# Starting the attention heads after seven of twelve projected pieces, and adding the low-rank output weights in the first program

### What does this kernel compute?

```python
q = x @ Wq + x @ q_A @ q_B            # x: layer norm of the residual; rank 16
k = x @ Wk + x @ k_A @ k_B
v = x @ Wv + x @ v_A @ v_B
...
q = _apply_rope(_rms_norm(q), cos, sin) * q_gain
k = _apply_rope(_rms_norm(k), cos, sin)
attn = softmax(where(causal, q @ k.T * HD ** -0.5, -inf))
y = attn @ v
vn = v / max(norm(v), 1e-12)
y_out = y - sum(y * vn) * vn
out = y_out @ Wproj + y_out @ p_A @ p_B
```

### What was edited?

Seven pieces are projected before the heads: the four of keys and values, then both query pieces of the first token tile and one of the second. The other five fill the steps 0 to 14; step 15 has no filling; six output blocks fill the steps 16 to 33. A product's eight blocks of three TensorE passes are dealt to steps as three, three and two, so that a product takes three steps where it took four. The low-rank part of the output weights is formed and added in the first program, and stored to DRAM, from where the second program loads the sum. Each key piece has its own buffer, and its squares go to a tile not yet used. The router's product is done for three token tiles ahead of the last layer norm, and for the last one behind it.

```diff
+ORDER = ((0, 0), (0, 1), (0, 2), (0, 3), (1, 0), (2, 0), (1, 1), (2, 1), (1, 2), (1, 3), (2, 2), (2, 3))
+AHEAD = 7
+FILLED = PIECES - AHEAD
+TAKEN = [3 * i + 3 for i in range(FILLED)]
+PIECE_SLOTS = {5: 5, 6: 9, 7: 13, 8: 19, 9: 25, 10: 31, 11: 37}
+ROWS_SLOTS = {8: 28, 9: 30, 10: 40, 11: 42, 12: 55, 13: 57}
+FILL_PARTS = (((0, 1), (2,)), ((3, 4), (5,)), ((6,), (7,)))
...
 # first program, TensorE
+                def low_products(n):
+                    if n == 0:
+                        pe.wait_ge(low_done, LOW_SPLIT)
+                    pe.wait_ge(biased, 4 * n + 4)
+                    for i in range(4):
+                        e = 4 * (n % 2) + i
+                        pe.matmul(bank[:, 4 * (n % 2) + i, :], p_s[0:3 * RANK, 0, e * P:(e + 1) * P],
+                                  p_s[0:3 * RANK, 1, (n // 2) * W:(n // 2 + 1) * W],
+                                  start=True, stop=True).then_inc(low_ready, 1)
...
                     g, h = divmod(w, 2)
+                    if h == 1 and 1 <= g <= 4:
+                        low_products(g - 1)
...
 # first program, VectorE
+                    if 1 <= g <= 4:
+                        dve.wait_ge(block_loaded, 16 * g)
+                        for i in range(4):
+                            n = 4 * (g - 1) + i
+                            dve.wait_ge(low_ready, n + 1)
+                            dve.tensor_tensor(w_block[:, i, :], w_block[:, i, :], bank[:, 4 * ((g - 1) % 2) + i, :],
+                                              ALU.add).then_inc(low_done, 1)
...
 # first program, GpSimd
+                for n in range(4):
+                    if n:
+                        pool.wait_ge(weff_stored, 16 * n)
+                    pool.dma_start(w_block[:, :, :], ins["attn_w"][6 + n].rearrange("p (b n) -> p b n", n=W)
+                                   ).then_inc(block_loaded, 16)
+                    pool.wait_ge(low_done, LOW_SPLIT + 4 * n + 4)
+                    pool.dma_start(weff[n].rearrange("p (b n) -> p b n", n=W), w_block[:, :, :]).then_inc(weff_stored, 16)
...
 # second program, TensorE ahead of the heads
-                for t in range(TB):
-                    project_low(0, t)
+                for i in range(TB):
+                    project_low(i)
                 project(1, 0, 0, DB, piece_bank(4))
-                project_low(1, 0)
...
-                project(2, 1, 0, DB, piece_bank(9))
-                project_low(2, 1)
-                turn_piece(7)
+                project_low(4)
+                project(2, 0, 0, DB, piece_bank(5))
+                project_low(5)
                 turn_piece(0)
-                pe.wait_ge(s["piece_out"], 2)
-                project(1, 2, 0, DB, piece_bank(6))
-                project_low(1, 2)
                 turn_piece(1)
+                pe.wait_ge(s["piece_copied"], 3)
+                project(1, 1, 0, DB, piece_bank(6))
+                project_low(6)
                 turn_piece(2)
                 turn_piece(3)
                 turn_piece(4)
...
 # second program, TensorE beside the heads
-                    o, e = st // 4, 2 * (st % 4) + part
+                    n, third = divmod(st if st < 3 * FILLED else st - 1, 3)
+                    if st == 3 * FILLED:
+                        return
+                    blocks_of = FILL_PARTS[third][part]
+                    for e in blocks_of:
+                        if n >= FILLED:
+                            output(n - FILLED, e, e + 1)
+                            continue
+                        i = AHEAD + n
+                        g, t = ORDER[i]
+                        if e == 0:
+                            pe.wait_ge(s["piece_copied"], i if n else TB)
+                        mm = project(g, t, e, e + 1, bank[:, FILL_BANK, :])
...
 # VectorE: the adds beside the heads are gone
-                def weights_add(i):
-                    w = 6 + i // 4
...
-                    dve.tensor_tensor(block, block, bank[:, Y_BANK, :], ALU.add).then_inc(s["ab_added"], 1)
...
+                    for w, turn in ((6, 10), (7, 12), (8, 16), (9, 18)):
+                        if st == turn:
+                            weights_lo(w)
...
 # behind the heads
                 output(7, 0, DB)
+                pe.wait_ge(d["xt_lo_done"], 6)
+                pe.wait_ge(d["rw_split"], 1)
+                route_rows(pe, bank[:, Y_BANK, :], F, 0, 3 * P)
                 turn_xn(3)
...
-                for e in range(DB):
-                    pe.matmul(bank[:, 6, :], rw_pair[:, e, :], xT_hi[:, e, :], start=e == 0, stop=False)
-                    mm = pe.matmul(bank[:, 6, :], rw_pair[:, e, :], xT_lo[:, e, :], start=False, stop=e == DB - 1)
-                mm.then_inc(s["logits_ready"], 1)
+                route_rows(pe, bank[:, LOGIT_BANK, :], F, 3 * P, T).then_inc(s["logits_ready"], 1)
```

More of the change, by code:

```diff
@@ L344, in _ @@
                         weights_lo(2 * g + 3)
+                    if g == 0:
+                        dve.tensor_copy(p_hi[0:3 * RANK, :, :], p_raw[0:3 * RANK, :, :]).then_inc(low_done, 1)
+                        dve.wait_ge(low_done, 1)
+                        for k in range(2):
+                            dve.scalar_tensor_tensor(p_s[0:3 * RANK, k, :], f32(p_hi[0:3 * RANK, k, :]),
+                                                     stack_mask[0:3 * RANK, k:k + 1], p_raw[0:3 * RANK, k, :],
+                                                     ALU.mult, ALU.add).then_inc(low_done, 1)
 H, HKV, HD = 16, 4, 64
@@ L363, with route_rows, attention @@
 MAXC = (2 * T - 16) // P + 16
[L365 to L370, removed]
+ORDER = ((0, 0), (0, 1), (0, 2), (0, 3), (1, 0), (2, 0), (1, 1), (2, 1), (1, 2), (1, 3), (2, 2), (2, 3))
[5 more added lines that the diff above has]
+FILL_PARTS = (((0, 1), (2,)), ((3, 4), (5,)), ((6,), (7,)))
+def route_rows(pe, out, F, first, last):
+    for e in range(DB):
+        w, rows = F["rw_pair"][:, e, :], slice(first, last)
+        pe.matmul(out[:, rows], w, F["xT_hi"][:, e, rows], start=e == 0, stop=False)
+        mm = pe.matmul(out[:, rows], w, F["xT_lo"][:, e, rows], start=False, stop=e == DB - 1)
+    return mm
+def attention(nc, m, ins, resid, QT, K, V, raw, s_sb, PT, at, kv_loaded, ident, y_dram, ln, d, F, weff, weff_stored):
     QT_hi, QT_lo = QT
@@ L472, in xt_bank, with heads, tile_of, last_of @@
                 return bank[:, n % 2, :]
[L473 to L490, removed]
+            return bank[:, 0 if n == 4 * TB - 1 else Y_BANK, :]
+        def heads(i):
+            return HKV if i < TB else 8
+        def tile_of(i):
+            return ORDER[i][1]
+        def last_of(t):
+            return ORDER.index((2, t))
+        def piece_row(i):
+            return key_piece[:, i, :] if i < TB else piece[:, (i - TB) % 3, :]
+        def by_heads(row, i):
+            return row[:, 0:heads(i) * HD].rearrange("p (h d) -> p h d", d=HD)
+        def half(row, i, k):
+            return by_heads(row, i)[:, :, k * 32:(k + 1) * 32]
+        def piece_bank(i):
+            return bank[:, (2, 3, 4, 5, 7, 6, 4)[i] if i < AHEAD else FILL_BANK, :]
+        def turn_bank(i):
+            return bank[:, i % 2 if i < 5 else Y_BANK, :]
         def keys_of(u):
@@ L506, in slot_read @@
                     return True
-            for t, at_slot in ROWS_SLOTS.items():
+            for n, at_slot in ROWS_SLOTS.items():
                 if at_slot == k:
-                    eng.wait_ge(s["xt_lo"], 2 * TB + 2 * t + 1)
+                    eng.wait_ge(s["xt_lo"], n + 1)
                     return True
@@ L583, in _, with root @@
                 pool.wait_ge(s["tab_loaded"], 64)
[L585 to L588, removed]
+                def root(i):
+                    n = heads(i)
+                    pool.wait_ge(s["piece_out"], i + 1)
+                    pool.tensor_scalar(ms[:, i % 3, 0:n], ms[:, i % 3, 0:n], 1.0 / HD, RMS_EPS,
                                        ALU.mult, ALU.add).then_inc(s["ms_done"], 1)
-                    pool.wait_ge(s["ms_done"], j + 1)
-                    pool.tensor_tensor(ms[:, j % 3, 0:n], ms[:, j % 3, 0:n],
+                    pool.wait_ge(s["ms_done"], i + 1)
+                    pool.tensor_tensor(ms[:, i % 3, 0:n], ms[:, i % 3, 0:n],
@@ L592, in root, with turn_by_sin @@
                                        consts[:, 1:2].to_broadcast([P, n]), ALU.pow).then_inc(s["rms_done"], 1)
-                def turn_by_sin(j):
-                    t, n = j % TB, heads(j)
-                    pool.wait_ge(s["normed"], j + 1)
+                def turn_by_sin(i):
+                    n = heads(i)
+                    pool.wait_ge(s["normed"], i + 1)
+                    if i >= 2:
+                        pool.wait_ge(s["rotated"], i - 1)
                     for k in range(2):
-                        pool.tensor_tensor(half(sq, j, 2, k), half(piece, j, 3, 1 - k),
-                                           sin[:, t, :].unsqueeze(1).to_broadcast([P, n, 32]),
```

(206 more changed lines are left out.)

226 lines of the change are left out of this document (82 added, 144 removed).

### Where does the old version spend its time?

One profiled execution on the slowest core, in us unless ns is written; L12 is line 12 of the kernel. 1 busy time (PEld: TensorE's weight loads), 2 busy tenths in 40 slices (PEclk: granted clock), 3 DMA queues, 4 the chain that ended last, 5 costly groups with the idle time before them and its releaser, 6 DMA issues. The chain is left out here.

```text
span 1489.3 us, 18128 instructions
## 1 busy us (share of the span) xinstructions
PE 1431.5 (96%) x6660; PEld 1165.8 (78%) x6660; DVE 846.5 (57%) x1231; ACT 527.7 (35%) x948; POOL 186.4 (13%) x254
## 2 busy tenths in 40 slices
PE   7999999999999999999999999688999899998998
PEld 6887888888888888888888888455778788877886
DVE  6454455554555455555545475666766576765655
ACT  3222322322232232223223223444443435665561
POOL 2000100000000000000000002522211013122032
PEclk9999999999999999999999999777999899999999
DMA  5222833333333333333332312110100456985765
GB/s 212 85 92 79 321 116 125 113 106 128 112 112 109 130 113 106 120 120 113 106 134 82 124 64 95 57 57 1 33 1 1 155 172 218 316 308 202 259 235 212
DMA packets 42301, 195.24 MB, mean 131 GB/s; under 512 B 5072, under 2 KB 5136, under 8 KB 31824
## 3 DMA queue, kind: packets, MB, share of 16 engines
q1 hardware_dynamic: 30080, 152.71, 29.3%
q0 software_dynamic: 8320, 27.57, 5.9%
q10 hardware_dynamic: 3840, 14.16, 2.4%
HBM read 178.16 MB, written 16.25 MB: 131 GB/s over the span
## 5 line engine op out<-in xcount | busy, mean ns | idle before, releaser
L32 PE MATMUL b_banks<-V_hi,b_PT_hi 128*128 128x512 f32 x512 | 205.6, 401 | 0.0
L32 PE MATMUL b_banks<-K_hi,QT_hi 128*128 128x512 f32 x512 | 200.0, 391 | 2.5 <-PEq L151 2.5
L34 PE MATMUL b_banks<-V_hi,b_PT_lo 128*128 128x512 f32 x512 | 200.2, 391 | 0.0
L34 PE MATMUL b_banks<-K_hi,QT_lo 128*128 128x512 f32 x512 | 199.9, 390 | 0.0
L33 PE MATMUL b_banks<-K_lo,QT_hi 128*128 128x512 f32 x512 | 199.7, 390 | 0.0
L33 PE MATMUL b_banks<-V_lo,b_PT_hi 128*128 128x512 f32 x512 | 199.6, 390 | 0.0
L971 ACT ACTIVATE b_PT_hi<-b_banks 128x512 fp32r<-128x512 f32 x64 | 38.3, 599 | 448.1 <-PE b_banks L684 448.1
L1200 DVE TENSOR_TENSOR b_scores<-b_banks,b_scores 128x512 f32<-128x512 f32 x64 | 44.2, 691 | 204.1 <-PE b_banks L34 204.1
L2163 DVE TENSOR_TENSOR e_lo<-e_raw,e_hi 128x1024 fp32r<-128x1024 f32 x80 | 95.1, 1230 | 39.6 <-ACT e_hi L1999 39.0
L32 PEld LDWEIGHTS b_banks<-K_hi,QT_hi 128*128 128x128 f32 x512 | 96.5, 188 | 22.9 <-issue 2.9
L34 PEld LDWEIGHTS b_banks<-V_hi,b_PT_lo 128*128 128x128 f32 x512 | 96.1, 188 | 21.0
(11 more groups left out here) (312 smaller groups left out, 2773.8 us busy)
## 6 DMA issues: line engine op xcount, KB each, us to landing
raw<-kv SPq DMA_DIRECT2D x60, 1024.0 KB, 4.7
e_raw<-w_up SPq DMA_DIRECT2D x40, 512.0 KB, 5.0
e_raw<-w_down SPq DMA_DIRECT2D x40, 512.0 KB, 6.1
b_scores<-mask POOLq DMA_DIRECT2D x64, 256.0 KB, 2.9
d_s_raw<-shared_w SPq DMA_DIRECT2D x32, 512.0 KB, 5.0
raw<-xattn_w SPq DMA_DIRECT2D x11, 1024.0 KB, 4.7
raw<-attn_w SPq DMA_DIRECT2D x10, 1024.0 KB, 4.8
y_dram<-c_zeros ACTq DMA_DIRECT2D x1, 6656.0 KB, 27.6
```

Of the source, the lines that this page charges most:

```text
L32: pe.matmul(out, lhs_hi, rhs_hi, start=first, stop=False)
L34: return pe.matmul(out, lhs_lo, rhs_hi, start=False, stop=last)
```

### What were the times without the change?

| | before |
|---|---|
| median of three runs | 1494.54 us |
| profiled execution | 1490.94 us, span 1489.3 us |
| TensorE busy | 1431.5 us (96%) |
| VectorE busy | 846.5 us (57%) |
| ScalarE busy | 527.7 us (35%) |
| GpSimd busy | 186.4 us (13%) |
| mean granted TensorE clock | 0.973 of full speed |

### What was expected?

From the middle of self attention on, TensorE was taken as the bound, with gaps where VectorE's rotated pieces come late. Heads ending 21 us earlier, less 4 for the first program, plus 3 for the router: 20 us, so 1475 us, between 1462 and 1488.

### Did it help?

The edit saved 2.4% of the run time.

The changed kernel takes 1459.02 us (median of four runs, 1454.53 to 1463.41) against 1494.35 us of the kernel before: 0.9762 of its time, with a 95% interval of 0.9728 to 0.9796.

A forecast was written before the change was run, and what follows sets the result against it.

The forecast's parts named there:

- start of the scores: Before the heads: scores begin once the first query piece is turned, at 947 us instead of 970.8, 24 us earlier.
- length of the heads: Heads, first scores to last result: 164.5 + 19 - 4 - 12 = 167 us, ending near 1114, 21 us earlier.
- first program: First program, saturated (20.00 of 20 us): sixteen added passes cost 4 us in full; adds and store have room.
- what stands between the heads and the shared expert: Between heads and shared expert: the router's product taken ahead gives back about 3 us.
- The step that failed: Heads: of an estimated 17 us lost to half clock and 12 to waits, perhaps 12 us together go.
- The moved pieces: Heads: three pieces of 24 passes, 5.3 us each, and half an output block add 19 us of TensorE.
- Late steps: Heads, where TensorE releases every unit: a step of 5.26 us becomes 5.7 with eight passes for six.
- The router: Router's product, taken ahead: gives back about 3 us.
- The strongest other side: Heads at half clock for most filled steps, about 6 us each not 3.5; store delays first program; about 1500 us; slower 0.06.

### Why was the prediction right in its direction and too small?

**The main cause.** The forecast was 20 us, the measurement 35 us (1494.35 to 1459.02). Work that stood ahead of the scores was moved to where it cost next to nothing: the scores start 28 us sooner, counted from the end of the projections' first part, and the heads, with three more pieces and half an output product in them, still became 5.8 us shorter (164.5 to 158.7), where they had been forecast to grow by 2.5. Moving the low-rank part of the output weights to the first program, alone, brings 12 us by the medians (1492.64 to 1480.75) and 10 by the ratio to the kernel before (0.9934). The new order and filling of the pieces bring the other 22 us by the medians (1480.75 to 1459.02), with the router's split, which by itself brings nothing that can be measured (1458.38 without it).

In the two traces, counted to the first product of the shared expert, the terms are: start of the scores 27.8 us (forecast 24), length of the heads 5.8 (forecast -2.5), first program -6.0 (forecast -4), and what stands between the heads and the shared expert 5.1 (forecast 3). They add up to 32.7 us, and the heads are most of the miss.

**The scores start earlier: right, 4 us too small.** The forecast was that the scores would begin once the first query piece is turned, 24 us earlier. Measured from the copy of the low-rank product of x, they begin after 37.5 us instead of 65.3: 28 us. The chain to the piece itself is 4.6 us shorter (36.1 for 40.7 us), which had been taken as nearly unchanged.

**The step that failed: 12 us for clock and waits in the heads.** The sum for the heads was 164.5, plus 19 for the moved work, less 4 for the low-rank passes, less 12 for half clock and waits together: 167 us. It had put the two losses at 17 and 12 us, and let 12 of these 29 go. Measured, far more went. TensorE's idle time in the heads fell from 10.8 to 5.1 us. The missing share of the granted clock was 0.12 of 164 us before and 0.01 of 159 us after, so that the loss by the clock fell from about 20 us to about 2 (an estimate from these rows). Together that is some 24 us where the sum had 12.

**What the products and adds did beside the heads.** With them taken out alone, the heads shorten by 14.3 us (164.5 to 150.2); with them put back into the changed kernel, the heads lengthen by 12.6 (158.7 to 171.3) and the whole by 14. The sum had 4 us for the sixteen passes, and the rest in the joint 12. In the old order the idle time falls by only 1.3 us with them gone (10.8 to 9.5), as other waits take the place of those for the adds; the clock (0.88 to 0.91) gives some 6 us. Put back, they bring 4.0 us of idle time (5.1 to 9.1) and little by the clock (0.99 to 0.98). What is left, about 7 us in either order (an estimate), is work of TensorE: 0.4 us a product where a pass is 0.22. So of the 24 us some 7 or 8 came with the products and adds gone, and 16 with the new order and filling.

**The moved pieces: more work than priced, and less time.** From the kernel with only the low-rank part moved to the changed one, TensorE does 103 instructions more in the heads (828 to 931), where the sum had counted 84 passes: the low-rank passes of the three pieces and their turning weren't in its 19 us. Yet the heads grow by 8.5 us only (150.2 to 158.7): 2.6 us up to the result of unit 15, where the moved pieces are, and 5.9 behind it. Late steps grew as forecast: a step of three blocks takes 5.94 us and one of two 5.27, against 5.26 before, and 5.7 had been forecast for their mean. What the early steps gave back is clock and waits: over the heads the granted clock was 0.88 before, 0.91 with the low-rank part moved, 0.99 after, and the idle time 10.8, 9.5 and 5.1 us.

**Is the filling what keeps the clock?** Two runs bear on it. Eighteen passes whose result nobody reads, put into unfilled steps of the kernel with only the low-rank part moved, raised the clock of a 20 us stretch from 0.57 to 1.00, and the heads ended 3.6 us earlier for more work. Eighty passes left out of the filled steps of the changed kernel lowered it from 1.00 to 0.78 in the first 45 us of the heads, and the kernel was as fast as with them (1458.66 and 1459.02 us). So in these steps the filling is nearly free: 18 us of passes cost no time that can be measured. How much of the 22 us is clock and how much the earlier start stays open: no run has the new order without any filling, and in the thinner kernel TensorE's waits for other engines grew too. The Trainium skill, "TensorE: Matmul & The Clock Gate", section "What's actually happening", says that the throttled state is the default and that activity lifts it; both runs agree with the second half (0.57 to 1.00 with passes added, 1.00 to 0.78 with passes left out).

**The first program: 6 us, not 4.** It was forecast as saturated, so that the sixteen products would cost their passes. They do, at their true price: the second program is 6.0 us later at the same place, of which the four groups of four products account for about 5.3 (1.33 us where one group stands in the trace), and neither the adds nor the store shows as a wait of TensorE there.

**The router: 3 us forecast, nothing measured.** With the router's product put back in one, the kernel took 1458.38 us, against 1459.02 with the split. Ahead of the shared expert 3.6 us are gained in the trace by the split (27.1 us for 30.8), and 2.3 lost again within twelve passes, because TensorE comes out of it at half clock (0.50, against 1.00 without the split).

**The strongest other side**, half clock through the filled steps and a store that delays the first program, came in neither part: the clock was 1.00 in the first 45 us of the heads, and the trace shows no wait of TensorE for the store.

### What carries over to other kernels?

Price a short product by the start of the passes around it, not by its columns: a change of shape between long passes can cost more than the product, and products of one shape are cheaper in a row. Count a small product whose result another engine takes between two steps as two waits in the chain, and look for a place where neither is on it, even at the price of a store and a load. Estimate what the clock takes from a stage (the missing share of the granted clock, times the stretch) and ask what would give it back, before pricing work that is moved there at its full cost. Where TensorE shows half clock in steps that other engines pace, work moved into them from a stage of their own costs little, and can pay for itself.

### What did the runs show of the hardware?

A product of 48 rows and 512 columns between passes of 128 rows put the passes behind it 0.6 us later at full clock, against 0.23 us for a pass of 128 rows. Four of them in a row cost 1.33 us, 0.33 each, and began some 0.27 us apart (an estimate from the 1.20 us that the four take to the end of the last, which takes 0.39). The Trainium skill, "TensorE: Matmul & The Clock Gate", section "Why this matters for your kernels", says that a single matmul of 32 rows takes the same time as one of 128. Products that follow each other come near to that here (0.27 us for 0.23); among passes of another shape 48 rows took more.

More work can take less time: with eighteen unread passes added, TensorE did 127 instructions in the 20 us in which it had done 85, and the heads ended 3.6 us earlier. And a stretch that the profile shows as fully busy need not be at full clock: before the change it was 5.00 of 5.00 us busy from 1005 to 1010 us at a granted clock of 0.50, with 16 instructions.
